# Routed experts in 24 tiles of two 64-row halves, with an expert to each half, in place of 31 tiles of 128 rows with one expert

## The edit

A tile is now two halves of 64 rows (HALF = 64), and each half has an expert of its own. Expert regions are cut into halves, so there are at most 2048 / 64 + 16 = 48 of them, which make 24 tiles; 24 are always run. The table has 48 entries; entry j is the upper half of tile j, entry 24 + j its lower half.

- `load_tile` issues two DMAs of 64 rows for each tile, and loads registers for four tiles with two loads.
- `tile_up` and `tile_down` issue two matmuls where there was one: one with 64 stationary columns that writes PSUM partitions 0 to 63, one that writes 64 to 127. The first takes its weights from up_w (down_w) at the register's address as before, the second from up_now (down_now).
- `pick_weights(j)` is new, on DVE: it copies the lower half's weights from up_w and down_w, at an address from a DVE register, into one of five slots, 128x512 and 128x256 elements. Two tiles are picked ahead of the loop, then tile j + 2 ahead of `tile_hid(j)`. DVE loads registers for it.
- The transpose of h is made one turn later, beside that of the next tile's rows: `turn_tile(j+1)`, `turn_h(j-2)`, `tile_up(j)`, `tile_down(j-2)`. ACT's `tile_ht` moves with it.
- `warm(n, bank)` is new, on PE: n matmuls of ident by ident into a PSUM bank that is free, in eight places between 85 us and the first tile; 34 in all.
- `up(3)` moves behind `ranks(3)`, and the second half of `up(1)` ahead of `turn_hat(2)`.
- In `task`, `features(after)` comes ahead of `spread_t(after)`. `norm_stats(0)` moves from the last head of unit 5 to head 1 of unit 6, `norm_stats(1)` from the last head of unit 6 to head 1 of unit 7.

```diff
-    TILES = TOKENS * TOP // P + EXPERTS - 1
+    TILES = (TOKENS * TOP // HALF + EXPERTS) // 2
...
-                sp.dma_start(x_in[:, j % X_SLOTS, :], x_rows[bass.ds(x_of[0][j % 8], P), :]
-                             ).then_inc(tile_landed[j % X_SLOTS], 16)
+                for i in range(2):
+                    sp.dma_start(x_in[HALF * i:HALF * (i + 1), j % X_SLOTS, :],
+                                 x_rows[bass.ds(x_of[0][i][j % 4], HALF), :]
+                                 ).then_inc(tile_landed[j % X_SLOTS], 16)
...
-                if h == 7 and done is not None and after < NU:
-                    norm_stats(done)
...
+            def pick_weights(j, e):
+
+                if j >= W_SLOTS:
+                    dve.wait_ge(y_done, j - W_SLOTS + 1)
+                mark(dve.tensor_copy(up_now[:, j % W_SLOTS].rearrange("p k f -> p (k f)"),
+                                     up_w[:, bass.ds(e, 1), :, :].rearrange("p s k f -> p (s k f)")))
+                settle()
+                dve.tensor_copy(down_now[:, j % W_SLOTS], down_w[:, bass.ds(e, 1), :].rearrange("p s d -> p (s d)")
+                                ).then_inc(picked, 1)
...
+            load_experts(0)
+            for j in range(W_AHEAD):
+                pick_weights(j, of_tile[j])
             base(1)
             for j in range(TILES):
+                if j % 8 == 4 and j + 4 < TILES:
+                    load_experts(j // 8 + 1)
+                if j + W_AHEAD < TILES:
+                    pick_weights(j + W_AHEAD, of_tile[j + W_AHEAD])
                 tile_hid(j)
                 result_rows(j)
...
+            def warm(n, bank=1):
+
+                pe.wait_ge(*nat_free[bank])
+                to = ps_feat[:, 0, 0:P] if bank == 2 else ps_nat[:, bank, 0:P]
+                for _ in range(n):
+                    pe.matmul(to, ident[:], ident[:], start=True, stop=True)
...
                 if j == 1 and after < NU:
+                    features(after)
                     spread_t(after)
-                    features(after)
...
-            def tile_up(j, e):
+            def tile_up(j):
+                pe.wait_ge(picked, j + 1)
                 pe.wait_ge(xt_out, j + 1)
                 if j >= 2:
                     pe.wait_ge(h_done, j - 1)
-                to = ps_edge[j % 2][:, 0, :].rearrange("p (k f) -> p k f", k=2)
                 for c in range(C):
-                    last = pe.matmul(to, xt[:, j % 2, c, :], up_w[:, bass.ds(e, 1), :, c * P:(c + 1) * P],
-                                     start=(c == 0), stop=(c == C - 1))
+                    for i in range(2):
+                        rows_at = slice(HALF * i, HALF * (i + 1))
+                        last = pe.matmul(ps_edge[j % 2][rows_at, 0, :].rearrange("p (k f) -> p k f", k=2),
+                                         xt[:, j % 2, c, rows_at],
+                                         up_w[:, bass.ds(experts[j], 1), :, c * P:(c + 1) * P] if i == 0 else
+                                         up_now[:, j % W_SLOTS, :, c * P:(c + 1) * P],
+                                         start=(c == 0), stop=(c == C - 1))
                 last.then_inc(ug_done, 1)
```

More of the change, by code:

```diff
@@ L25 @@
 TOP = 2
-X_SLOTS, Y_SLOTS, R_SLOTS = 7, 4, 8
+HALF = P // 2
+X_SLOTS, Y_SLOTS, R_SLOTS, W_SLOTS, W_AHEAD = 7, 4, 8, 5, 2
 UNITS = ((0, 0), (1, 0), (2, 0), (3, 0), (0, 1), (1, 1), (2, 1), (3, 1))
@@ L78, in flamingo_block @@
         seen_f = sb("seen_f", [P, EXPERTS])
-        fills = sb("fills", [P, EXPERTS, N // P * B])
+        fills = sb("fills", [P, EXPERTS, TOKENS // HALF])
         upto = sb("upto", [P, EXPERTS, EXPERTS])
@@ L261, in flamingo_block @@
         xt_done, xt_out, ug_done = sem("xt_done"), sem("xt_out"), sem("ug_done")
+        picked = sem("picked")
         th_done, hq_done, h_done = sem("th_done"), sem("hq_done"), sem("h_done")
@@ L324, in load_tile @@
             def load_tile(j):
-                if j % 8 == 0:
-                    x_of[0] = nc.values_load_multi_w_load_instructions(
-                        table_i[0:1, 1, j:min(j + 8, TILES)], engines=[mybir.EngineType.SP], min_val=0,
+                if j % 4 == 0:
+                    x_of[0] = [nc.values_load_multi_w_load_instructions(
+                        table_i[0:1, 1, i * TILES + j:i * TILES + j + 4], engines=[mybir.EngineType.SP], min_val=0,
                         max_val=EXPERTS * TOKENS, skip_runtime_bounds_check_because="tables() makes no larger row")[1]
+                        for i in range(2)]
                 if j == 0:
@@ L1064, in _ @@
                     row_maxima(k + 1)
+                if h == 1:
+                    norm_stats(0)
                 if h == 2:
@@ L1069, in _ @@
                     feature_weights(k + 1)
-                if h == 7:
-                    norm_stats(1)
             k = NU - 1
@@ L1074, in _ @@
                 edge(k, h)
+                if h == 1:
+                    norm_stats(1)
                 if h == 2:
@@ L1112, in _, with load_experts @@
             shared_step(3)
+            dve.wait_ge(up_landed, 64)
+            dve.wait_ge(down_landed, 32)
+            dve.wait_ge(table_i_ready, 1)
+            of_tile = []
+            def load_experts(n):
+                of_tile.extend(nc.values_load_multi_w_load_instructions(
+                    table_i[0:1, 0, TILES + 8 * n:TILES + 8 * n + 8], engines=[mybir.EngineType.DVE], min_val=0,
+                    max_val=EXPERTS - 1,
+                    skip_runtime_bounds_check_because="tables() takes the smaller of it and the last expert")[1])
+            load_experts(0)
+            for j in range(W_AHEAD):
+                pick_weights(j, of_tile[j])
             base(1)
             for j in range(TILES):
+                if j % 8 == 4 and j + 4 < TILES:
+                    load_experts(j // 8 + 1)
+                if j + W_AHEAD < TILES:
+                    pick_weights(j + W_AHEAD, of_tile[j + W_AHEAD])
                 tile_hid(j)
@@ L1357, in tile_down @@
                     pe.wait_ge(y_ready, j - 1)
-                pe.matmul(ps_y[j % 2], ht_r[:, j % 2], down_w[:, bass.ds(e, 1), :], start=True, stop=True
-                          ).then_inc(y_done, 1)
+                for i in range(2):
+                    rows_at = slice(HALF * i, HALF * (i + 1))
+                    last = pe.matmul(ps_y[j % 2][rows_at], ht_r[:, j % 2, rows_at],
+                                     down_w[:, bass.ds(experts[j], 1), :] if i == 0 else down_now[:, j % W_SLOTS, :], start=True, stop=True)
+                last.then_inc(y_done, 1)
             pe.wait_ge(const_ready, 8)
@@ L1405, in _ @@
             route(1)
+            warm(4)
             weighted(k, 2)
@@ L1408, in _ @@
             up(0)
+            warm(6)
             ranks(1)
@@ L1412, in _ @@
             turn_pv(k)
+            up(1, (1,))
             turn_hat(2)
-            up(1, (1,))
+            warm(1)
             route(2)
@@ L1420, in _ @@
             turn_hat(3)
+            warm(2)
             route(3)
+            down(1)
+            warm(2)
+            ranks(3)
             up(3)
-            down(1)
-            ranks(3)
+            warm(8)
             turn_table()
```

34 lines of the change are left out of this document (18 added, 16 removed).

## The computation

```
x = x + tanh(g_xattn) * gat(ctx, mask = layernorm(x))      # two graph attention layers, 8 heads of 32
x = x + tanh(g_ffn) * ffn(layernorm(x))

def ffn(x):                                   # 1024 tokens, 16 experts of width 128, 2 chosen for each token
    logits = flat @ router_w.T
    _, topk_idx = top_k(logits + router_bias, 2)
    combine = the softmax scores of the two, scaled to sum to one
    for e in range(16):
        h = silu(flat @ Wu[e]) * (flat @ Wg[e])
        out = out + combine[:, e:e + 1] * (h @ Wd[e])
    out = out + silu(flat @ Su) * (flat @ Sg) @ Sd         # one shared expert of width 256
```

## The kernel as it stood

| | us |
|---|---|
| median of three runs | 210.89 |
| lowest, highest | 209.03, 215.83 |
| the profiled execution | 209.78 |
| its span | 208.0 |
| PE busy in it | 175.5 (84%) |
| DVE busy | 142.7 (69%) |
| ACT busy | 104.5 (50%) |
| POOL busy | 86.1 (41%) |
| chain that ended last: PE, DVE | 56%, 23% |

### One profiled run, no edit

One profiled execution on the slowest core, in us unless ns is written; L12 is line 12 of the kernel. 1 busy time (PEld: TensorE's weight loads), 2 busy tenths in 40 slices (PEclk: granted clock), 3 DMA queues, 4 the chain that ended last, 5 costly groups with the idle time before them and its releaser, 6 DMA issues.

```text
span 208.0 us, 3739 instructions
## 1 busy us (share of the span) xinstructions
PE 175.5 (84%) x988; PEld 126.8 (61%) x988; DVE 142.7 (69%) x464; ACT 104.5 (50%) x280; POOL 86.1 (41%) x123
## 2 busy tenths in 40 slices
PE   0287997999999999899778772699999999999932
PEld 0165555576666575566557661478888888877821
DVE  6987999688979799999988758034334433342592
ACT  2073656295787472957035500036777777773100
POOL 7067536212141416160573756003566655566000
PEclk9999999699999999999799885569999999999995
DMA  4799999999999900000021122512555555522583
GB/s 131 216 411 427 424 421 417 411 424 392 282 349 372 375 23 0 3 0 2 25 78 54 71 82 91 140 50 79 159 172 159 166 160 153 169 88 84 209 316 104
DMA packets 19319, 39.98 MB, mean 192 GB/s; under 512 B 2625, under 2 KB 14338, under 8 KB 17122
## 3 DMA queue, kind: packets, MB, share of 16 engines
q1 hardware_dynamic: 16112, 32.18, 44.1%
q0 software_dynamic: 2256, 6.18, 7.8%
q10 hardware_dynamic: 930, 1.38, 1.8%
HBM read 15.46 MB, written 24.27 MB: 191 GB/s over the span
## 4 chain that ended last, share of the span: by engine, by line
PE 56%; DVE 23%; issue 7%; POOL 4%; DMA 4%; ACT 3%; ACTq 1%; POOLq 0%; DVEq 0%; SPq 0%
PE ps_edge L1342 13%; PE ps_pv L1219 9%; DVE prob L857 9%; PE ps_pv L1358 7%; PE ps_edge L1203 4%; PE ps_nat L1333 4%; PE ps_nat L1230 3%; PE ps_feat L1183 3%; PE ps_edge L1302 2%; PE ps_rows L1166 2%; PE ps_nat L1145 2%; DVE x_res L1033 1%; DMA x_rows<-prob,pos 1%; POOL x_rows L469 1%; PE ps_nat L1192 1%
## 5 line engine op out<-in xcount | busy, mean ns | idle before, releaser
L857 DVE SCALAR_TENSOR_TENSOR prob<-ps_edge,t_nat,mask_t 128x256 f32<-128x256 f32 x128 | 53.9, 476 | 5.9 <-PE ps_edge L1203 4.9
L477 POOL DMA_INDIRECT y_tok<-pv_t,y_row x31 | 29.7, 959 | 32.8 <-issue 18.1
L1219 PE MATMUL ps_pv<-prob,feat 128*33 128x256 f32 x256 | 35.7, 402 | 1.3 <-DVE prob L857 1.3
L1342 PE MATMUL ps_edge<-up_w,xt 128*128 x124 | 33.0, 390 | 0.0
L1017 DVE SCALAR_TENSOR_TENSOR mask<-mask,ps_edge 128x128 f32<-128x128 f32 x31 | 8.9, 288 | 29.7 <-ACT mask L666 29.7
L1342 PEld LDWEIGHTS ps_edge<-up_w,xt 128*128 128x128 f32 x124 | 22.0, 198 | 1.8
L1219 PEld LDWEIGHTS ps_pv<-prob,feat 128*33 128x33 f32 x256 | 12.6, 114 | 14.2 <-issue 5.3
L406 POOL TENSOR_TENSOR rows_r<-rows_q,rows_h 128x256 fp32r<-128x256 f32 x8 | 5.8, 729 | 34.4 <-ACT rows_h L539 34.4
L1203 PE MATMUL ps_edge<-rows_r,sel_row 128*128 128x256 f32 x64 | 17.0, 353 | 2.9 <-DVE prob L857 2.6
L1358 PE MATMUL ps_pv<-down_w,x_less 128*128 x62 | 18.8, 387 | 0.0
L660 ACT ACTIVATE xt<-ps_nat 128x256 f32<-128x256 f32 x31 | 11.7, 377 | 13.7 <-PE ps_nat L1333 13.6
(11 more groups left out here) (178 smaller groups left out, 324.8 us busy)
## 6 DMA issues: line engine op xcount, KB each, us to landing
x_rows<-x_t SPq DMA_DIRECT2D x16, 1024.0 KB, 16.7
mask_t<-x_rows SPq DMA_DIRECT2D x31, 129.0 KB, 2.2
up_w<-in_wu SPq DMA_DIRECT2D x1, 2048.0 KB, 30.3
up_w<-in_wg SPq DMA_DIRECT2D x1, 2048.0 KB, 11.3
down_w<-in_wd SPq DMA_DIRECT2D x1, 2048.0 KB, 10.4
x_res<-in_x SPq DMA_DIRECT2D x3, 256.0 KB, 4.0
out<-x_res SPq DMA_DIRECT2D x3, 256.0 KB, 2.1
prob<-y_tok SPq DMA_DIRECT2D x2, 256.0 KB, 3.9
```

The costliest lines, as they stand in the source:

```text
L477: pool.indirect_dma_start(y_tok[:], bass.IndirectOffsetOnAxis(y_row[:, j % R_SLOTS:j % R_SLOTS + 1], 0), y_sb[:, j % Y_SLOTS, :], None).th ...
L857: last = dve.scalar_tensor_tensor(prob[:, n % 4, c, :], ps_edge[n // 2 % 2][:, h % 2, :], t_nat[:, k % 2, c, 0, h:h + 1], mask_t[:, a, c, ...
L1219: last = pe.matmul(ps_pv[at:at + HO, j, :], feat[:, k % 2, c, h, :], prob[:, (HEADS * k + h) % 4, c, :], start=(c == 0), stop=(c == C - 1))
L1342: last = pe.matmul(to, xt[:, j % 2, c, :], up_w[:, bass.ds(e, 1), :, c * P:(c + 1) * P], start=(c == 0), stop=(c == C - 1))
```

## Timing with the edit

New time over old: 0.962, so faster.

The changed kernel takes 202.11 us (median of four runs: 201.63, 201.48, 207.57, 202.58). The kernel before took 215.83, 210.89, 209.03 and 212.83 in the runs beside them. The ratio of the two is 0.962, with a 95% interval of 0.949 to 0.974: faster. The profiled execution took 201.63 us, its span is 199.5 (before: 209.78 and 208.0).

What follows compares the result with a forecast made beforehand. PE was taken to bound the tile loop, at 1.626 us a tile. From the profiled 209.78: -3.6 loop, -1.1 first tile, -1.2 clock, -0.95, -0.8 and -0.5 attention give 201.6 us; range 198.0 to 208.0.

Steps and rivals of the forecast that it cites:

- The tile loop: Tile loop on PE: 24 tiles at 1.95 us, the halves running in pairs, for -3.6 us.
- The picks: DVE's weight copies in the tile loop: DVE needs 1.75 us a tile, under PE's 1.95, so they lie beside PE's work.
- the fast reading: DVE's copies in the loop: lower bound 0.84 us a tile, from a cast of 1024 elements run in 0.55.
- Rival 1: Tile loop: DVE becomes the bound through POOL; mild 205.2 to 208.8 us, chance 0.17; serious 213.6, chance 0.08.
- SP: Tile loads: two DMAs a tile cost nothing in the loop, but tile 0 lands later, +0.5 us once.
- The routing's tail: Ahead of the tiles: ranks(3) no longer behind up(3), first scatter of graph 3 earlier, POOL late next, -1.6 us.
- The step from there to the first scatter took 1.63: Routing of graph 3: from ranks(3) to the first scatter 1.63 us, so that scatter at 122.0 to 122.8.
- The table is no hindrance: Table ahead of the first tile: turned at 127.43 before, it comes as much earlier as the first scatter.
- They end some 2 us before the first tile lands: Sixteen fillers in the last waits ahead of the tiles end before tile 0 lands, so part stays at slow clock.
- The clock: First tiles, PE at half clock until about 138.8: fillers bring -1.2 us, of 0 to -2.6.
- Rival 2: Fillers ahead of unit 7 and the table cost what they should bring: 205.7 us, chance 0.12.
- The attention: Attention units: features first -0.95 us, clock behind that wait -0.8, norm_stats(0) moved away from POOL's work -0.5.

Runs made afterwards that it cites:

- fillers at both ends: Changed kernel without the four filler places between turn_hat(2) and turn_table, those ahead of ranks(1) and behind down(2) kept: 201.7 us, ratio 0.961.
- the full-width run: Changed kernel with one matmul of 128 stationary columns where there are two of 64, lower halves' own experts left out: 200.5 us, ratio 0.960.

## Afterwards

### Why the prediction was right, and where errors cancelled

Forecast 201.6, measured 202.11. The profiled executions, on whose scale the forecast was made, went from 209.78 to 201.63. That the sum comes out to a few hundredths there is luck: 1.4 us of it is most likely chance at the end, one term failed (1.9 us), one cost was missing (1.0), and the loop and the clock together gave 1.6 us more than forecast. What was right is the mechanism of the largest term, the loop, and its size within 0.6.

**The tile loop: right, -4.2 instead of -3.6.** A tile takes 1.92 us; the rows gave 1.90, and I added 0.05 to them for the unknown. 24 x 1.925 = 46.2 against 50.4. The halves pair as in the earlier trace rows, and the changes of form cost 0.15 + 0.15 (I had 0.12 + 0.15). Putting the turn of h beside the others was the condition: with it behind, the ratio is 0.998.

**The picks: right.** 0.42 and 0.29 us for the copies, 0.71 together against my bounds of 0.84 and 1.45, so even faster than the fast reading. With the rest DVE needs 1.45 a tile (I took 1.75), under 1.92. Rival 1 did not come: the loop stays at 1.92 even with a third copy. The Trainium skill ("SBUF — State Buffer", the section on the two separate sides) calls the port pair an exclusive lock held for a whole instruction. Here a copy of 0.46 us ran within a send of 0.96, so of a send at most a part can hold it, and its price was 0.16 to 0.25 us where the two met.

**SP: right.** From the last scatter's start to the turn of tile 0 it was 133.53 - 128.30 = 5.23 us before, 5.72 without the last fillers and 5.98 without the two ahead of ranks(3), where tile 0 is turned as it lands too: 0.5 to 0.75 for the second DMA.

**The routing's tail, -1.6: this step failed.** The step "`ranks(3)` can go at 120.3 to 121.2" was right: on PE it went in time. "The step from there to the first scatter took 1.63" was not: DVE got the signal 2.6 us behind the product. Against both_hot the first scatter came 0.26 later than before, not 1.6 earlier. Putting up(3) back costs nothing (201.7). `placed` waits no more when the fillers between turn_hat(2) and route(3) are gone with the rest of the middle ones (1.57 to 1.73 in three runs). Taking away the two ahead of ranks(3) alone, or the eight behind up(3) alone, doesn't help. But in two of these three runs the signal of the table's turn is 2.0 and 3.05 us late instead, in one of them without any filler. So the fillers move the wait; that they cause it isn't shown, and why signals come late stays open. In the third, with fillers at both ends, neither is late, and in its trace tile 0 and the end come 1.9 and 1.7 us sooner: the first scatter stands 2.59 us behind both_hot where it was 4.48 before, 1.9 less with 1.6 forecast. That hints that the term was there to be had; one trace doesn't show it. "The table is no hindrance ... and comes as much earlier" was wrong by the 0.46 us that its 48 entries cost DVE: it was turned 1.50 us earlier, `placed` began 1.96 earlier.

**The fillers ahead of the first tile: a cost that I put at nothing.** "They end some 2 us before the first tile lands" was wrong: down(2) began at 128.28, since the table came late, and PE first loads registers (1.04 us behind `table_i`) and runs at half clock, so sixteen records took 2.91 us up to 133.24 and tile 0 waited 1.0 us (0.8 by its own trace, where it had landed at 132.31). With the tail's failure (+1.9) that makes the first tile 0.45 earlier where 2.25 + 1.1 = 3.35 was forecast: 2.9 us short.

**The clock: -2.65 instead of -1.2.** It was full from 132.6 on, so none of the 5.3 us at half of the earlier trace rows was left in the tiles. The run without the last eight gives 2.3 for it. From the first turn to up(4) it is 48.86 against 55.23 us, 6.4 less: 4.2 from the loop, 2.65 from the clock, less about 0.5 that the later turn of h adds at the loop's end (this remainder is argued, not shown). Rival 2 was near the truth in its outcome for the fillers as a whole: without them the ratio is 0.963 against 0.962. Of its mechanism the sixteen at the tail cost 1.0 (1.4 forecast), but six fillers at half clock behind up(0) did not come, since up(0) ran at full clock (98.48 to 100.31), and the clock's gain, which it had gone, was there.

**The attention: -2.22 instead of -2.25, its parts within 0.5 us of the forecast.** Up to unit 2: the third weighted of unit 1 starts at 35.41 instead of 36.23 (-0.8, forecast -0.95), and the clock gives 1.3 (forecast 0.8). norm_stats: its operation of two elements takes 0.16 us instead of 0.87, as forecast (0.88 again in the run with the attention as before), and the lead grows from 2.38 to 2.74 in unit 6 (-0.4, forecast -0.5). The swap gave another 0.3 in units 2 to 5 together (2.08 to 2.38), which I had not counted, and 0.4 were lost again at a transpose of unit 7 that waits for x_hat. Undone together, they come back.

**Sum.** -2.2 attention, +0.3 tail, +0.5 second DMA, +1.0 fillers, -6.4 loop and clock, -0.3 behind the tiles, -1.4 at the end: -8.5 on the span. The forecast had -8.15. If the last step is chance, the change is worth 7.1 us in these two executions; the ratio gives 8.1, with 5.5 to 10.7 as its interval.

### What to carry to other kernels

Work of another form on the same engine is priced by how often the form changes, not by its size: grouped, the halves cost 0.30 us a tile, and ungrouped 0.60, which ate the whole gain. A filler is PE work like any other: count from when it can start, at the clock it finds, and ask what stands behind it. A wait between two engines that was taken off the path should be looked for again at the next signal, here the table's behind that of the counts, before its gain is added to a sum. And where the times can't tell two kernels apart, distances between the same places of their traces show where one gains and the other loses.

### What the hardware showed that was not expected

- What waits for PE can start well behind the recorded end of PE's work: 2.6 us for ranks(3) and 0.9 for up(3) in the changed kernel, 1.4 to 2.3 us of idle DVE in all ten kernels with fillers between turn_hat(2) and the table, 2.0 and 3.05 for the turn of the table in two kernels without them (one without any filler), and 1.65 us for a down product of 0.59 in the full-width run. In the routing of the kernel before no wait of this kind was seen. The cause is open.
- With full-width products, the down product directly behind the up product takes 0.59 us; with one transpose between them, as in the kernel before, it takes 0.43.
- Copies from SBUF to SBUF in fp32: 128x512 in 0.42 us, 128x256 in 0.29, so 0.5 ns for each further element of a partition (0.13 / 256). An operation with a PSUM input takes the same 0.29 for 128 elements.
- The output's transfer behind the last operation took 2.1 to 2.2 us in eleven traces and 3.2 to 3.8 in three, of kernels that are the same there.
